# Expert tiles in the order of sequence groups, and the last layer's sums placed among the tiles

## The chip, the core and the metric

The program runs on one core of a Trainium2 chip. The core's engines work side by side, each through its own list of instructions in order, and wait for one another by semaphores: TensorE (PE) multiplies matrices, VectorE (DVE) and ScalarE (ACT) work element by element, GpSimd (POOL) does small arithmetic and the indirect transfers, and SyncE (SP) issues most transfers. Sixteen DMA engines move the data. The metric is the device time of one execution in microseconds (us).

## The reference, cut to what matters

A stream `x` of 16 sequences with 512 tokens of 128 features goes through four residual steps: softmax attention, a mixture of experts, linear attention, and the same mixture again.

```python
x = x + attention_a(layernorm(x))     # softmax attention, 8 heads
x = x + ffn(layernorm(x))
x = x + attention_b(layernorm(x))     # linear attention, running sums
x = x + ffn(layernorm(x))

def ffn(x):                           # 8 experts, 176 hidden units, 2 experts a token
    scores = softmax(x @ gate_w.T)
    topk_w, topk_idx = top_k(scores, 2)           # weights then made to sum to one
    for e in range(8):
        g, u = split(x @ w1[e])
        out += combine[:, e] * ((silu(g) * u) @ w2[e])
```

The reference works out every expert for every token and weighs most of them with zero. The kernel works out only the two that a token chose.

## The kernel before, in words

Four phases follow one another, with a barrier of all engines between them: attention with the first routing, the first expert layer (names beginning with `f`, built by `expert_phase` with `layer` 0), linear attention with the second routing (names beginning with `b`), and the second expert layer (`layer` 1, which also has `out`).

**Routing.** `Route` picks two experts for each token, one or two sequences at a time (a group; `GROUPS` has the sizes: eleven groups in the first layer, nine in the second: 2, 2, 2, 2, 2, 2, 2, 1, 1 sequences). For each choice it finds the row in `sorted_rows`, a buffer in HBM in which each expert has a region of its own, and POOL scatters the normalised tokens there (`gpsimd_scatter`, L489, 128 tokens a scatter). Within a region the rows are in the order of the tokens. When all groups are placed, `vector_tables` (L425 to 458) works out on VectorE which 256 rows each of the 71 tiles takes and of which expert: the tables `tile_row` and `tile_expert`. It counts the tiles of each expert, adds up those of the lower experts, and so tile 0 and those behind it belong to expert 0, then come expert 1's, and so on. `sync_end` (L240) waits for this table, then writes 256 padding rows behind each expert's last row (eight stores, L246, each with its row read into a register first), and waits for these and for the last scatters. Then comes the barrier.

**Tiles.** A tile is 256 rows of one expert; unused tiles read padding. The engines go through them in a pipeline of steps `s`. SP, for each tile `i`, reads the row number and asks for the rows (`load_rows`, L1134, 132 KB, eight buffers: it waits until tile `i - 8` is stored), then reads the expert and asks for the weights (`load_weights`, L1142, 312 KB, four buffers: it waits until tile `i - 4` has gone through its last product). TensorE transposes the rows (`f_turned`, L1175), multiplies by the first weights (`f_main`, L1185, and `f_rest`, L1189), by the second (`f_y`) and transposes back (`f_back`). ScalarE copies and applies silu; VectorE multiplies (`product_main` L1255, `product_last` L1261) and weighs the result (`scale`, L1271, into `f_y_rows`, four buffers). POOL scatters these rows to the places of their tokens in `token_rows` (`store`, L1298, two scatters a tile), a buffer in HBM with one half for each of a token's two choices.

**Sums.** Each sequence of `x` needs its two halves of `token_rows` added. The first layer's sums are made in the linear phase. The last layer's come behind all tiles: SP waits until the last tiles are stored, loads a sequence's pair (`f_pair`, L1156, two transfers of 256 KB, three buffers), POOL adds the two (`f_added`, L1309), VectorE adds them to `x_all` (L1275), and SP stores that sequence to `out` (L1161, L1166).

## Time and profile before

| | |
|---|---|
| three runs | 1441.98 us in the middle, 1418.71 to 1443.33 |
| profiled execution | 1438.27 us |
| its span, first to last instruction | 1436.5 us |
| busy share of PE, DVE, ACT, POOL | 80%, 60%, 53%, 51% |
| attention phase ends | 680 us |
| tiles of the first expert layer | 681 to 882 us |
| linear phase ends | 1187 us |
| tiles of the last layer | 1187 to 1390 us |
| sums of the last layer | 1390 us to the end |

The shares of the whole span mean little here, since each phase has its own limit. The rows in a later section are read by stage: which engine works without a pause, what the others wait for, and how long before its use a transfer is asked for. A row of the timeline has the start in us, the duration, the engine and line, what it writes and reads, how many instructions are merged into it, and in brackets how long its engine sat idle before it and what ended that. SPq means the issue of a transfer by SP; the transfer itself lands later.

### The profile page before, as it was taken

How to read it: one execution, taken by the hardware profiler on the slowest of the kernel's cores; microseconds unless marked ns; L12 is line 12 of the kernel's file. 1: busy time of each engine (PE TensorE's matmuls, PEld its weight loads, DVE VectorE, ACT ScalarE, POOL GpSimd, SP SyncE). 2: the span in 40 equal slices, each digit the busy share in tenths (PEclk: the TensorE clock that was granted, in tenths of full speed). 3: DMA queues.
4: the chain of work that ended last, by engine and by line, in shares of the span. 5: the costliest groups of instructions: out<-in, count | busy, mean ns of one | idle time of the engine just before them, and what ended most of it. 6: DMA issues, size and time to landing. Idle time of an engine off the chain costs nothing. (4 is left out here: it accounts for less than half of the span.)

```text
span 1436.5 us, 22713 instructions
## 1 busy us (share of the span) xinstructions
PE 1144.3 (80%) x5928; PEld 696.6 (48%) x5928; DVE 856.5 (60%) x2489; ACT 756.9 (53%) x1712; POOL 725.8 (51%) x912
## 2 busy tenths in 40 slices
PE   1889988898989888881899993898888607999940
PEld 0333333333333333330788883665556406888830
DVE  1677777777777787514344443899888633444422
ACT  1267767676767676540455552556655304555520
POOL 3211234343333362224477775238888774777764
PEclk9999989999989899755899997899999758999985
DMA  4335353243323333101677774212211126777748
GB/s 153 58 51 117 49 117 76 58 68 59 69 56 65 60 75 62 23 16 62 193 218 224 225 220 125 71 45 67 68 33 43 40 83 184 217 221 225 216 156 273
DMA packets 106319, 159.51 MB, mean 111 GB/s; under 512 B 23557, under 2 KB 54938, under 8 KB 106192
## 3 DMA queue, kind: packets, MB, share of 16 engines
q1 hardware_dynamic: 88912, 123.93, 34.0%
q0 software_dynamic: 17280, 34.13, 7.3%
q8 instruction: 50, 0.82, 0.2%
q14 instruction: 77, 0.63, 0.2%
HBM read 91.05 MB, written 47.26 MB: 96 GB/s over the span
## 5 line engine op out<-in xcount | busy, mean ns | idle before, releaser
L927 DVE TENSOR_REDUCE a_neg_max<-a_max 128x1 f32<-128x512 f32 x512 | 338.9, 682 | 116.3 <-PE a_max L685 113.2
L843 ACT ACTIVATE a_probs<-a_score 128x512 f32<-128x512 f32 x512 | 295.9, 596 | 136.4 <-PE a_score L708 134.4
L1298 POOL DMA_INDIRECT token_rows<-f_y_rows,f_rows x284 | 279.1, 983 | 137.2 <-issue 89.2
L708 PE MATMUL a_score<-q_stack,k_stack 64*128 64x512 f32 x512 | 237.2, 516 | 19.7 <-ACT a_probs L843 18.9
L685 PE MATMUL a_max<-k_stack,q_stack 64*128 64x512 f32 x512 | 235.4, 517 | 5.0 <-DMA k_stack<-a_k_lo 4.1
L1255 DVE TENSOR_TENSOR f_act<-f_silu,f_main 128x256 f32<-128x256 f32 x142 | 59.7, 421 | 232.6 <-ACT f_silu L1228 232.6
L708 PEld LDWEIGHTS a_score<-q_stack,k_stack 64*128 64x128 f32 x512 | 94.6, 207 | 190.6 <-ACT a_probs L843 142.1
L720 PE MATMUL a_pv<-a_probs,a_v_ones 128*32 128x512 f32 x1024 | 162.8, 710 | 0.2
L489 POOL DMA_INDIRECT sorted_rows<-a_r_rows,a_r_places x128 | 124.2, 970 | 65.0 <-issue 35.5
L1185 PE MATMUL f_main<-f_x_turned,f_weights 128*128 128x256 f32 x568 | 148.8, 385 | 0.0
L489 POOL DMA_INDIRECT sorted_rows<-b_r_rows,b_r_places x128 | 129.4, 1011 | 37.3 <-issue 37.0
L1175 PE MATMUL f_turned<-ident,f_rows 128*128 128x128 f32 x284 | 56.3, 281 | 64.5 <-DMA f_rows<-sorted_rows 64.5
L1239 ACT COPY f_y_columns<-f_y 128x256 f32<-128x256 f32 x142 | 52.8, 372 | 101.3 <-PE f_y L1198 101.3
L685 PEld LDWEIGHTS a_max<-k_stack,q_stack 64*128 64x128 f32 x512 | 94.9, 207 | 16.8 <-DVE a_neg_max L927 9.7
L1185 PEld LDWEIGHTS f_main<-f_x_turned,f_weights 128*128 128x128 f32 x568 | 98.6, 194 | 7.8
L1223 ACT COPY f_x_turned<-f_turned 128x256 f32<-128x256 f32 x142 | 53.6, 378 | 75.9 <-PE f_turned L1175 75.7
L472 POOL TENSOR_TENSOR a_r_shifted<-a_r_moments,a_r_eps 128x4 f32<-128x4 f32 x16 | 3.2, 199 | 168.9 <-DVE a_r_moments L338 168.9
L1228 ACT ACTIVATE f_silu<-f_main 128x256 f32<-128x256 f32 x142 | 54.4, 383 | 62.7 <-PE f_main L1185 62.7
L1189 PE MATMUL f_rest<-f_x_turned,f_weights 128*112 128x256 f32 x284 | 85.8, 384 | 0.0
L1196 PE MATMUL f_y<-f_act,f_weights 128*128 128x256 f32 x284 | 85.2, 382 | 0.0
L1198 PE MATMUL f_y<-f_rest_act,f_weights 128*128 128x256 f32 x284 | 84.5, 379 | 0.0
L1175 PEld LDWEIGHTS f_turned<-ident,f_rows 128*128 128x128 f32 x284 | 39.2, 143 | 82.8 <-DMA f_rows<-sorted_rows 69.9
(280 smaller groups left out, 2069.2 us busy)
## 6 DMA issues: line engine op xcount, KB each, us to landing
f_weights<-packs SPq DMA_DIRECT2D x142, 312.0 KB, 3.1
f_rows<-sorted_rows SPq DMA_DIRECT2D x142, 132.0 KB, 2.7
q_stack<-a_q_hi SPq DMA_DIRECT2D x64, 128.0 KB
k_stack<-a_k_hi SPq DMA_DIRECT2D x64, 128.0 KB
b_pair<-token_rows SPq DMA_DIRECT2D x32, 256.0 KB, 3.0
f_pair<-token_rows SPq DMA_DIRECT2D x32, 256.0 KB, 3.8
token_rows<-f_y_rows,f_rows POOLq DMA_INDIRECT x284, 3.1
x_all<-in_x SPq DMA_DIRECT2D x16, 256.0 KB, 5.5
```

The costliest lines, as they stand in the source:

```text
L489: pool.indirect_dma_start(out=self.dispatch.sorted_rows[:, :], out_offset=bass.IndirectOffsetOnAxis(ap=self.places[k][i][:, c:c + 1], axis=0),
L685: pe.matmul(max_ps[j % 3][:, :], stacked_head(q_stack, q, h)[:, c * P:(c + 1) * P], stacked_head(k_stack, q, h), start=True, stop=True).th ...
L708: pe.matmul(score_ps[i % 2][:, :], stacked_head(k_stack, q, h)[:, c * P:(c + 1) * P], stacked_head(q_stack, q, h), start=True, stop=True). ...
L720: pe.matmul(pv_ps[32 * side:32 * side + 32, :], v_ones[q][:, c, h, :], probs[i % (2 * BURST)][:, :], start=(c == 0), stop=(c == CH - 1)).t ...
L843: act.activation(probs[i % (2 * BURST)][:, :], score_ps[i % 2][:, :], ACT.Exp, scale=HEAD ** -0.5)\
L927: dve.tensor_reduce(neg_max[:, h, c:c + 1], max_ps[j % 3][:, :], AX.X, ALU.max, negate=True)\
L1175: last = pe.transpose(turned_ps[i % 2][:, c * P:(c + 1) * P], rows[i % ROW_BUFFERS][:, c, 0:D], ident[:, :])
L1185: last = pe.matmul(main_ps[i % 2][:, half, :], w[:, half * MAIN:(half + 1) * MAIN], x, start=True, stop=True)
L1189: pe.matmul(rest_ps[0:BLOCK3, :], w[:, 2 * MAIN:AT_DOWN], x, start=True, stop=True)\
L1196: pe.matmul(y_ps[:, :], w[:, AT_DOWN:AT_DOWN + D], act_f[i % 2][:, :], start=True, stop=False)
L1198: pe.matmul(y_ps[:, :], w[:, AT_DOWN + D:PACK], rest_f[i % 2][:, :], start=False, stop=True)\
L1298: pool.indirect_dma_start(out=dispatch.token_rows[:, :], out_offset=bass.IndirectOffsetOnAxis(ap=rows[n][:, c, AT_ID:AT_ID + 1].bitcast(U3 ...
```

## The change

**The tables.** Tiles are put in the order of the group of sequences to which their first row belongs, and by expert within a group. For each group and expert the new `vector_tables` rounds the rows so far up to whole tiles (adding 2 to the power of 31, which in float32 leaves multiples of 256), takes the differences, and adds up what comes before. Each partition now stands for one tile, so that the result is a column; `tensor_tables` has TensorE transpose it, and VectorE copies it into the tables, which are one row now. `sync_end` waits for the first step alone before the padding, and for the finished tables at its end.

**The sums.** A sequence's rows lie in tiles that come before a known number: `tiles_until(b)`, four for each sequence up to the end of its group, and seven. The last layer therefore loads and adds a sequence behind that tile, among the others: SP loads the pair at `summed_behind(b) - 2`, VectorE adds both halves straight into `x_all`, one in a step and one in the next, and ACT, not SP, issues the store two steps behind the first add. POOL adds nothing any more. The number of tiles, what each holds, and the buffers of rows and weights stay as they are.

```diff
@@ sync_end
-        sp.wait_ge(self.tables, self.TABLE_STEPS)
+        sp.wait_ge(self.tables, 1)
...
         for g in range(len(self.groups.sizes), len(self.groups.sizes) + self.buffers):
             sp.wait_ge(d.scattered[self.buffer(g)], self.scattered_before(g))
+        sp.wait_ge(self.tables_copied, 1)
@@ vector_tables
...
+        step(1, dve.tensor_copy(self.pad_row[:, :], self.next_row[:, count, :]))
+        step(2, dve.tensor_tensor(self.tokens_of[:, :, :], self.next_row[:, 1:count + 1, :], per_group(d.region[:, :]),
+                                  ALU.subtract))
+        step(3, dve.tensor_scalar(self.over[:, :, :], self.tokens_of[:, :, :], (SLOTS - 1) / 2, ROUNDED_TO_SLOTS,
+                                  ALU.add, ALU.add))
...
+        step(6, dve.tensor_tensor(self.lower_parts[:, :, :, :],
+                                  d.below[:, :, :].unsqueeze(1).to_broadcast([P, count, EXPERTS, EXPERTS]),
+                                  self.started[:, :, :].unsqueeze(2).to_broadcast([P, count, EXPERTS, EXPERTS]),
+                                  ALU.mult))
...
+        dve.wait_ge(self.tables_turned, 1)
+        dve.tensor_copy(d.tile_expert[:, :], self.small_ps[0:1, P:P + TILES])
+        dve.tensor_copy(d.tile_row[:, :], self.small_ps[0:1, 0:TILES]).then_inc(self.tables_copied, 1)
+
+    def tensor_tables(self, pe):
+
+        pe.wait_ge(self.tables, self.TABLE_STEPS + 1)
+        pe.transpose(self.small_ps[0:1, 0:P], self.tile_place[:, 0:1], self.ident[:, :])
+        pe.transpose(self.small_ps[0:1, P:2 * P], self.tile_place[:, 1:2], self.ident[:, :])\
+            .then_inc(self.tables_turned, 1)
@@ expert_phase
+    SUM_LAG, LOAD_AHEAD, STORE_LAG = 10, 2, 2
...
+        def tiles_until(b):
+
+            g = groups.of[b]
+            return CHOICES * CH * P // SLOTS * (groups.first[g] + groups.sizes[g]) + EXPERTS - 1
+
+        def summed_behind(b):
+
+            return tiles_until(b) + SUM_LAG + 2 * (b - groups.first[groups.of[b]])
@@ expert_phase, sync
-            for n in range(ROW_BUFFERS):
-                sp.wait_ge(rows_stored[n], stored_before(LAST_USE[n] + ROW_BUFFERS))
-            for b in range(SEQS if out is not None else 0):
-                n = b % SUM_BUFFERS
-                at_least(sp, summed, b - SUM_BUFFERS + 1)
+            def load_pair(b):
+                n, end = b % SUM_BUFFERS, tiles_until(b)
+                for j in range(end - ROW_BUFFERS, end):
+                    sp.wait_ge(rows_stored[j % ROW_BUFFERS], stored_before(j + ROW_BUFFERS))
+                at_least(sp, x_done, b - SUM_BUFFERS + 1)
...
+            for i in range(TILES):
+                load_rows(i)
+                load_weights(i)
+                for b in range(SEQS if out is not None else 0):
+                    if summed_behind(b) - LOAD_AHEAD == i:
+                        load_pair(b)
...
+            for b in range(SEQS if out is not None else 0):
+                if summed_behind(b) - LOAD_AHEAD >= TILES:
+                    load_pair(b)
@@ expert_phase, scalar
+            def store(b):
+                act.wait_ge(x_done, b + 1)
+                act.dma_start(out[b].rearrange("(p c) d -> p c d", c=CH), x_all[:, b, :, :]).then_inc(stored, 16)
+
             for s in range(TILES + 2):
+                for b in range(SEQS if out is not None else 0):
+                    if summed_behind(b) + STORE_LAG == s:
+                        store(b)
@@ expert_phase, vector
+                dve.tensor_tensor(x_all[:, b, :, :], x_all[:, b, :, :], pair[n][:, k, :, :], ALU.add)\
+                    .then_inc((first_added, x_done)[k], 1)
...
+                for b in range(SEQS if out is not None else 0):
+                    if s - 1 <= summed_behind(b) <= s:
+                        add(b, s - summed_behind(b))
@@ expert_phase, gpsimd
-            def add_pair(b):
...
-                pool.tensor_tensor(added[b % 2][:, :, :], pair[n][:, 0, :, :], pair[n][:, 1, :, :], ALU.add)\
-                    .then_inc(summed, 1)
```

The first place is SP's queue in the last layer, at the tile behind whose weights the first pair is loaded. Before (L1142 are weights, L1132 reads a row number into a register, L1134 asks for the rows):

```order
L1142 DMA f_weights<-packs 128x624
L1132 TENSOR_LOAD d_tile_row
L1132 ISA x2
L1134 ISA
L1134 DMA f_rows<-sorted_rows 128x264
```

The same place in the change (the lines are now L1189, L1179 and L1181, and L1199 is a pair):

```order
L1189 DMA f_weights<-packs 128x624
L1199 DMA f_pair<-token_rows 128x512 x2
L1179 TENSOR_LOAD d_tile_row
L1179 ISA x2
L1181 ISA
L1181 DMA f_rows<-sorted_rows 128x264
```

Two transfers of a pair, and the waits that they carry, now stand between a tile's weights and the next tile's rows; this happens at twelve of the 71 tiles.

The second place is the end of SP's queue. Before, behind the last weights:

```order
L1142 DMA f_weights<-packs 128x624
L1156 DMA f_pair<-token_rows 128x512 x6
L1161 DMA out<-x_all 128x512
L1156 DMA f_pair<-token_rows 128x512 x2
L1161 DMA out<-x_all 128x512
```

and so on through all sixteen sequences. In the change the queue ends with this:

```order
L1187 TENSOR_LOAD d_tile_expert
L1187 ISA x2
L1189 ISA
L1189 DMA f_weights<-packs 128x624
L1199 DMA f_pair<-token_rows 128x512 x8
```

Eight transfers, four sequences, are left behind the last weights, and no store to `out` is in SP's queue any more.

The third place is VectorE's queue among the tiles (L1314 is `product_main`, L1330 `scale`, L1320 `product_last`, L1339 the new add):

```order
L1314 TENSOR_TENSOR f_act<-f_silu,f_main 128x256
L1330 TENSOR_TENSOR f_y_rows<-f_back,f_rows 128x256
L1320 TENSOR_TENSOR f_rest_act<-f_silu_rest,f_rest 48x256
L1339 TENSOR_TENSOR x_all<-x_all,f_pair 128x512
L1314 TENSOR_TENSOR f_act<-f_silu,f_main 128x256
```

Before, the three products followed one another alone, and the sixteen adds stood at the end of the queue; now one add follows `product_last` in each of two consecutive steps.

## Rows read from the trace of the kernel before

**Rows 1.** The page's first line.
```profile
span 1436.5 us, 22713 instructions
```

**Rows 2.** Stretches: us; busy of PE, PEld, DVE, ACT, POOL; PEclk, DMA share, GB/s.
```profile
1187.00:1196.00 9.00, 3.89 (x13) 2.91 (x14) 0.82 (x3) 2.49 (x5) 0.00 (x0) 0.52 0.53 151
1255.00:1370.00 115.00, 114.92 (x618) 97.11 (x617) 47.40 (x132) 62.25 (x177) 85.50 (x88) 1.00 0.74 220
1398.00:1430.00 32.00, 0.00 (x0) 0.00 (x0) 9.02 (x14) 0.00 (x0) 16.53 (x13) 0.50 0.93 309
```

**Rows 3.** Timeline of one tile of the last layer: start, us, engine, idle before.
```profile
1371.83 0.40 DVE L1261 TENSOR_TENSOR f_rest_act<-f_silu_rest,f_rest 48x256 f32<-48x256 f32 x1
...
1372.06 0.38 PE L1175 MATMUL f_turned<-ident,f_rows 128*128 128x128 f32 x2
...
1373.14 0.59 PE L1189 MATMUL f_rest<-f_x_turned,f_weights 128*112 128x256 f32 x2
...
1373.76 0.42 DVE L1255 TENSOR_TENSOR f_act<-f_silu,f_main 128x256 f32<-128x256 f32 x1 [1.52 <-ACT f_silu L1228]
```

**Rows 4.** Timeline, SP: rows of tiles 63, 64, 65 are asked for.
```profile
1352.41 0.34 SPq L1134 DMA_DIRECT2D f_rows<-sorted_rows  x1
...
1356.26 0.34 SPq L1134 DMA_DIRECT2D f_rows<-sorted_rows  x1
...
1358.81 0.34 SPq L1134 DMA_DIRECT2D f_rows<-sorted_rows  x1
```

**Rows 5.** Timeline, PE: tiles 63, 64, 65 begin (the first transposes).
```profile
1356.16 0.38 PE L1175 MATMUL f_turned<-ident,f_rows 128*128 128x128 f32 x2
...
1358.77 0.38 PE L1175 MATMUL f_turned<-ident,f_rows 128*128 128x128 f32 x2
...
1361.60 0.44 PE L1175 MATMUL f_turned<-ident,f_rows 128*128 128x128 f32 x2
```

**Rows 6.** The tile `f_rows` over the last layer: issue to landing.
```profile
DMA to landing us min/median/max: 2.2/3.0/4.1
```

**Rows 7.** Timeline from the last tile's last store to the end.
```profile
1388.02 0.98 POOL L1298 DMA_INDIRECT token_rows<-f_y_rows,f_rows  x1 [0.30 <-issue]
...
1390.26 2.71 SPq L1156 DMA_DIRECT2D f_pair<-token_rows  x6
...
1393.64 1.26 POOL L1309 TENSOR_TENSOR f_added<-f_pair 128x512 f32<-128x512 f32 x1 [4.64 <-DMA f_pair<-token_rows]
...
1395.65 0.34 SPq L1161 DMA_DIRECT2D out<-x_all  x1
...
1396.04 0.92 SPq L1156 DMA_DIRECT2D f_pair<-token_rows  x2
...
1432.26 0.69 DVE L1275 TENSOR_TENSOR x_all<-x_all,f_added 128x512 f32<-128x512 f32 x1 [1.99 <-POOL f_added L1309]
```

**Rows 8.** Timeline of the end of the attention phase.
```profile
661.75 0.17 DVE L433 CAST a_r_pad_row<-a_r_next_row 128x8 int32<-128x8 f32 x1
...
667.89 0.20 DVE L458 TENSOR_SCALAR d_tile_row<-a_r_within 128x71 int32<-128x71 f32 x1
...
669.27 8.37 SPq L246 DMA_DIRECT2D sorted_rows<-d_pad  x8
...
672.11 0.96 POOL L489 DMA_INDIRECT sorted_rows<-a_r_rows,a_r_places  x1 [0.30 <-issue]
...
680.41 0.55 DVE L1279 MEMSET f_rest_act<- 128x256 f32 x2 [12.33 <-PEq L1829]
```

**Rows 9.** Timeline of the end of the linear phase.
```profile
1162.80 8.10 SPq L246 DMA_DIRECT2D sorted_rows<-d_pad  x8
...
1182.51 0.96 POOL L489 DMA_INDIRECT sorted_rows<-b_r_rows,b_r_places  x1 [0.30 <-issue]
...
1187.22 0.55 DVE L1279 MEMSET f_rest_act<- 128x256 f32 x2 [25.23 <-PEq L1829]
```

**Rows 10.** Timeline, linear phase: a scatter beside an add of two SBUF inputs.
```profile
1045.28 0.95 DVE L1571 TENSOR_TENSOR b_sums<-b_parts 128x768 f32<-128x768 f32 x1
...
1045.35 1.80 POOL L489 DMA_INDIRECT sorted_rows<-b_r_rows,b_r_places  x1 [0.16 <-issue]
...
1047.45 0.96 POOL L489 DMA_INDIRECT sorted_rows<-b_r_rows,b_r_places  x1 [0.30 <-issue]
```

**Rows 11.** Timeline, PE: the first tiles of the last layer.
```profile
1193.28 1.91 PE L1185 MATMUL f_main<-f_x_turned,f_weights 128*128 128x256 f32 x4
...
1195.94 1.03 PE L1185 MATMUL f_main<-f_x_turned,f_weights 128*128 128x256 f32 x4
```

More of the change, by code:

```diff
@@ L394, in vector_choose @@
             at_least(dve, self.ranked, g * self.RANK_STEPS)
-            last = dve.tensor_tensor(r["row"], rank[:, 1:n + 1, :], per_chunk(self.next_row[i]), ALU.add)
+            last = dve.tensor_tensor(r["row"], rank[:, 1:n + 1, :], per_chunk(self.next_row[:, g, :]), ALU.add)
         if step == 18:
@@ L425, in vector_tables @@
     def vector_tables(self, dve):
-        d, end = self.dispatch, self.next_row[len(self.groups.sizes) % 2]
+        d, count = self.dispatch, len(self.groups.sizes)
         def step(n, instruction):
@@ L438, in vector_tables @@
-        step(3, dve.tensor_reduce(self.tiles_of[:, :], self.full[:, :, :], AX.X, ALU.add))
-        dve.tensor_reduce(self.all_tiles[:, :], self.tiles_of[:, :], AX.X, ALU.add)
-        step(4, dve.tensor_tensor(self.earlier_tiles[:, :, :], d.below[:, :, :],
-                                  self.tiles_of[:, :].unsqueeze(1).to_broadcast([P, EXPERTS, EXPERTS]), ALU.mult))
-        step(5, dve.tensor_reduce(self.first_tile[:, :], self.earlier_tiles[:, :, :], AX.X, ALU.add))
-        numbers = d.tile[:, :].unsqueeze(2).to_broadcast([P, TILES, EXPERTS])
@@ new lines, in vector_tables @@
+        step(3, dve.tensor_scalar(self.over[:, :, :], self.tokens_of[:, :, :], (SLOTS - 1) / 2, ROUNDED_TO_SLOTS,
+                                  ALU.add, ALU.add))
+        step(4, dve.tensor_scalar(self.ends[:, 1:count + 1, :], self.over[:, :, :], ROUNDED_TO_SLOTS, None,
+                                  ALU.subtract))
+        dve.tensor_reduce(self.total[:, :], self.ends[:, :, :], AX.X, ALU.add)
+        dve.tensor_tensor(self.ends_at[:, :, :], self.ends[:, 0:count, :], per_group(d.region[:, :]), ALU.add)
@@ new lines, in vector_tables @@
+        step(5, dve.tensor_tensor(self.started[:, :, :], self.ends[:, 1:count + 1, :], self.ends[:, 0:count, :],
+                                  ALU.subtract))
+        step(6, dve.tensor_tensor(self.lower_parts[:, :, :, :],
+                                  d.below[:, :, :].unsqueeze(1).to_broadcast([P, count, EXPERTS, EXPERTS]),
+                                  self.started[:, :, :].unsqueeze(2).to_broadcast([P, count, EXPERTS, EXPERTS]),
+                                  ALU.mult))
+        step(7, dve.tensor_reduce(self.lower[:, :, :], self.lower_parts[:, :, :, :], AX.X, ALU.add))
@@ new lines, in vector_tables @@
+        step(8, dve.tensor_tensor(self.start[:, :, :], self.lower[:, :, :],
+                                  self.total[:, 0:count].unsqueeze(2).to_broadcast([P, count, EXPERTS]), ALU.add))
+        dve.tensor_tensor(self.first_row[:, :, :], self.ends_at[:, :, :], self.start[:, :, :], ALU.subtract)
+        step(9, dve.tensor_scalar(self.begun[:, :, :], self.start[:, :, :], d.tile_start[:, :], None, ALU.is_le))
+        step(10, dve.tensor_reduce(self.begun_count[:, :], self.begun[:, :, :].rearrange("p g e -> p (g e)"), AX.X,
+                                   ALU.add))
@@ L1248, in _ @@
                     copy_y(s - 2)
+            for b in range(SEQS if out is not None else 0):
+                if summed_behind(b) + STORE_LAG >= TILES + 2:
+                    store(b)
         @block.vector
@@ L1288, in _ @@
                     product_last(s - 1)
+                for b in range(SEQS if out is not None else 0):
+                    if s - 1 <= summed_behind(b) <= s:
+                        add(b, s - summed_behind(b))
             for b in range(SEQS if out is not None else 0):
-                add(b)
+                for k in range(CHOICES):
+                    if summed_behind(b) + k >= TILES + 3:
+                        add(b, k)
         @block.gpsimd
```

133 lines of the change are left out of this document (64 added, 69 removed).

## The prediction

> **What bounds the kernel now.** I began with the stages. The span ends at 1436.5 us [rows 1]; the profiled execution took 1438.27 us, so 1.77 us lie outside it, and the median of the three runs shown is 1441.98, 0.3% above that execution. The two stages that the change aims at are the last: the 71 tiles of the last layer (1187 to 1390) and the sums behind them (to the end). In the tiles TensorE is busy 114.92 of 115.00 us at full granted clock [rows 2]; a tile takes 2.60 us, read from first transpose to first transpose [rows 5]. So TensorE sets the pace, but three others run close behind it. POOL spends 2 x (0.98 + 0.30) = 2.56 us a tile on its two scatters [rows 7]. The DMA engines are busy 74% at 220 GB/s, against 93% at 309 GB/s while the sums run [rows 2]. And SP: it asks for a tile's rows at 1352.41 and TensorE begins that tile at 1356.16, 3.75 us later [rows 4, 5], while such a load lands 2.2 to 4.1, in the middle 3.0 us after its issue [rows 6]. That leaves 0.75 us. The reader should keep this number: the order of SP's queue is what a load among the tiles must not disturb.
>
> Next I read the end. The last scatter begins at 1388.02; SP asks for the first pairs at 1390.26, POOL begins the first sum at 1393.64, and from there 16 sums follow until VectorE's last add ends at 1432.26 + 0.69 = 1432.95 [rows 7]. All of these 46 us are exposed: TensorE has no instruction there [rows 2].
>
> **Step 1: the tail (-37.9 us).** `summed_behind(b)` gives 25, 27, 33, 35, 41, 43, 49, 51, 57, 59, 65, 67 for the first twelve sequences and 73, 75, 77, 81 for the last four, and a load is issued two tiles earlier. So twelve loads stand among the tiles, and four behind the last weights. Of these four, three wait for stores that end before the last tile's, and VectorE adds them while POOL still scatters; what is left behind the last scatter is sequence 15 alone. Its pair is asked for at 1390.26 as now, and has landed by 1393.64 at the latest (now six loads go out together, then only two). Two adds of 0.69 us with 0.05 us between them (SP's gap between the end of one issue, 1395.65 + 0.34, and the next, 1396.04 [rows 7]) end at 1395.07. From VectorE's last add to the end of the span it is now 1436.5 - 1432.95 = 3.55 us, for the output's store. ACT issues that store instead of SP; nothing before shows ACT issuing one, so I take SP's. New end: 1398.6, a gain of 37.9 us. POOL's 16 sums of 1.26 us go entirely.
>
> **Step 2: the end of the attention phase (-3.6 us), of the linear phase (0).** SP now waits for the whole table (done at 667.89 + 0.20) before it reads the pad rows and issues eight pad stores, from 669.27 over 8.37 us; the next phase begins at 680.41 [rows 8]. With the wait lowered to the first step, the pad row of 661.75, the stores run some 6 us earlier, and end before the scatters do. Then the last scatter, at 672.11, is what is late: behind the linear phase's last scatter the next phase began 1187.22 - 1182.51 = 4.71 us later [rows 9], so here at 676.8. Gain: 3.6 us. In the linear phase the pad stores are out by 1170.9 and the scatters end the phase already [rows 9], so nothing is gained. The new table has 16 steps instead of 13, two transposes and two copies behind them. It may take 8 us from 661.9 (the old one took 6.2 [rows 8]) and still end under the scatters; without that cover each us more would count.
>
> **Step 3: what twelve loads cost among the tiles (+8.4 us).** Each stands between a tile's weights and the next tile's rows. It adds nine waits, all met already since the rows of eight tiles further on have waited for the same stores, at no more than 0.05 us each, and two issues of 0.92 us together [rows 7]: 1.4 us in which the next rows are not asked for. Behind those rows TensorE waits, and nothing else covers it than the 0.75 us. One place in the trace shows what such a delay does: SP asked for tile 64's rows 3.85 us after tile 63's instead of 2.60, 1.25 us late. Tile 64 still began on time, 2.51 us behind its issue; tile 65 began 0.23 us late [rows 4, 5]. So a late issue lands faster, because the weights in front of it have gone by, and 1.25 us cost about 0.25, not 0.5. For 1.4 us I take 0.4. But a pair also puts 512 KB in front of the rows: 1.7 us of transfer at 309 GB/s. Lower bound: it fits into the gap that SP's delay makes and the loss is 0.25 x 12 = 3 us, or nothing if the looser pace that a stall leaves covers the next load. Upper bound: the whole 1.4 + 1.7 us less the 0.75, 2.3 x 12 = 28 us. The nearest row being tile 64's, I take 0.4 plus 0.3 for the transfer: 0.7 x 12 = 8.4 us.
>
> The other additions I cost at nothing. VectorE's two adds a sequence stand behind `product_last`, where it sits idle 1.52 us before the next product; 0.69 fits [rows 3, 7]. Their pair was asked for more than two tiles before. ACT's store waits for the second add, with the copy of the next tile's rows queued behind it. The add ends 0.74 us behind `f_rest_act` (1372.23), the issue takes 0.34, so that copy is at most 1.1 us late. What depends on it soonest is `f_rest` of a tile, which now begins 0.9 us behind `f_rest_act` [rows 3]: at most 0.2 x 12 = 2.4 us, inside the range. The order of the tiles alone changes no tile: each still holds 256 rows of one expert, and each loads its own weights now as before.
>
> One row speaks against the adds. In the linear phase a scatter of POOL that began 0.07 us into an add with two SBUF inputs took 1.80 us, a later one 0.96 [rows 10]. The products among the tiles now have one of their inputs in PSUM; the 24 adds have both in SBUF. That is the third rival. The Trainium skill (SBUF — State Buffer, section "Who interferes with whom") states it as a rule: a VectorE instruction with two SBUF inputs and a GpSimd instruction that reads SBUF exclude each other, and the later one waits. By that rule, the trace agrees.
>
> **Sum.** 1438.27 - 37.9 - 3.6 + 8.4 = 1405.2 us; I say 1405.
>
> **Rivals.**
> (a) The loads are hidden: SP's delay is made up and no tile starts late. For it: tile 64 on time. Against: tile 65, and TensorE without any idle time to give. 1438.27 - 41.5 = 1396.8.
> (b) The transfers fill up. By share, the tiles take 0.74; two pairs and two stores in eight tiles are 1.57 MB in 20.8 us, 75 GB/s, or 0.93 x 75 / 309 = 0.23 more: 0.97. For it: this is more than the sums reached alone. Against: it is still below one, and SP's issue, not bandwidth, delays the rows. At a loss of 15 to 28 us: 1412 to 1425. The Trainium skill (DMA: Bandwidth & Descriptors, section "Issuing engines are not separate DMA queues") says that a store issued by ACT shares the DMA engines with all others; it speaks for this one, and no run here shows it yet.
> (c) POOL becomes the bound. Each add holds a scatter for up to its 0.69 us [rows 7, 10]: 24 x 0.69 = 16.6, less POOL's margin of 0.04 us in 46 tiles, 1.8: 1396.8 + 14.8 = 1411.6. Against: only a scatter that begins within the add is held, and any stall of TensorE gives POOL the time back.
> (d) Slower than before: TensorE's clock. The last layer's first tiles run at a granted clock of 0.52 [rows 2], close to the lower of its two levels (1.2 of 2.4 GHz), and four matmuls of `f_main` take 1.91 us there against 1.03 [rows 11]. If the stalls by the loads brought this back, a tile would cost 2.60 x 1.91 / 1.03 - 2.60 = 2.2 us more; it takes (1441.98 x 1.02 - 1396.8) / 2.2 = 34 of the 46 tiles to be slower by over 2%. Against: tile 65's stall lies in a stretch whose granted clock is 1.00 [rows 2, 5].
>
> **Chances.** Forecast (1400 to 1412) 0.50; (a) 0.14; (b) 0.22; (c) 0.08; (d) 0.03; the rest, such as loads of changing experts' weights being dearer, 0.03. A change of 2% is about what a measurement of this kernel can tell from none: it lies at 1413 and 1471. Faster: the forecast, (a) and half of (c) less a little, 0.64; within: (b) and what is left, 0.32; slower: 0.04. The range runs from (a) less 3 us for the tail's own terms, 1394, to the top of (b), 1424.
>
> **What would show it.** Right: 1398.6 - 1390.26, some 8 us, between the asking for the last pair and the end; ends of the attention and linear phases equally far behind their last scatter; `f_pair` issues among the weights, and TensorE idle on `f_rows` right behind each, under a us, with tiles between at 2.60. Wrong: tiles behind a load that begin 2 us late, or all tiles slower (b); scatters of 1.3 us and more beside the adds, with VectorE waiting for stores (c); a granted clock under 1 in the tiles (d); a wait of VectorE for `f_pair`, which I have put at nothing.

## The result, and the profile after

The changed kernel takes 1405.18 us, the median of four runs (1400.9 to 1409.34); the kernel before took 1442.65 beside it, the median of four (1418.71 to 1444.65). The ratio that the comparison gives is 0.9865, with a 95% interval of 0.9819 to 0.9911: shorter, but by less than the 2% from which this study counts a kernel as faster. The comparison leaves out runs that it takes for disturbed, so its ratio lies above that of the two medians, 0.974. The time forecast, 1405, came out; the sections below show that it did so with one term too small and one stretch of the kernel that happened to be short.

The profiled execution of the changed kernel took 1400.9 us. The first line of its page:

```profile
span 1399.1 us, 22779 instructions
```

The busy time of each engine in three stretches of it: the beginning of the last layer (at 1175.1 us here, 1187 before), the tiles beside which sums run, and the end. They answer to [rows 2].

```profile
core 0: us, PE busy (x) PEld busy (x) DVE busy (x) ACT busy (x) POOL busy (x), PEclk, DMA share, GB/s
1175.00:1184.00 9.00, 3.74 (x11) 2.68 (x12) 0.67 (x3) 2.41 (x4) 0.00 (x0) 0.50 0.54 152
1232.00:1376.00 144.00, 132.76 (x693) 107.71 (x692) 67.50 (x173) 71.66 (x198) 97.22 (x100) 1.00 0.86 263
1390.00:1398.00 8.00, 0.00 (x0) 0.00 (x0) 1.38 (x2) 0.00 (x0) 0.00 (x0) 0.50 0.37 122
```

TensorE was busy 114.92 of 115.00 us in the tiles before; now it idles 11 of 144. The granted clock is 1.00 there as before, the higher of its two levels, so the lost time is idle time and not slow time; at the layer's beginning it is 0.50, as it was 0.52. The DMA share rose from 0.74 to 0.86. The end is short, and nothing of it is POOL's.

What TensorE waited for in these tiles, from the view of one tile, the turned rows, in the changed kernel (us, times):

```profile
engine op xcount: duration ns min/median/max, first and last start us, forms
L1224 PEld LDWEIGHTS f_turned<-ident,f_rows x102: 137/141/144, 1230.4 to 1376.3; 128*128 128x128 f32 x102
L1224 PE MATMUL f_turned<-ident,f_rows x102: 272/273/330, 1230.6 to 1376.4; 128*128 128x128 f32 x102
...
its engine sat idle before it (us, times) until:
  DMA f_rows<-sorted_rows: 31.1, 41
```

The 31.1 us count the idle time of TensorE's loader (20.0, 24 times) and of its matmuls (11.1, 17 times), which lie partly side by side; in the kernel before the same two together were 2.6, 7 times, from 1242 to 1375 us. In this stretch TensorE waits for rows and for nothing else.

The end of the changed kernel, in order of time (start, us, engine, line, operation; behind it the idle time before it and what ended it). It answers to [rows 7].

```profile
1388.77 1.02 POOL L1367 DMA_INDIRECT token_rows<-f_y_rows,f_rows  x1 [0.30 <-issue]
1391.38 0.79 SPq L1199 DMA_DIRECT2D f_pair<-token_rows  x2
1394.66 1.42 DVE L1339 TENSOR_TENSOR x_all<-x_all,f_pair 128x512 f32<-128x512 f32 x2 [5.73 <-DMA f_pair<-token_rows]
```

One sequence is left behind the last scatter: its pair asked for at 1391.38, added from 1394.66 to 1396.08, stored by 1399.1. From the beginning of the last scatter to the end it is 10.33 us, where it was 1436.5 - 1388.02 = 48.48.

The end of the attention phase, which answers to [rows 8]:

```profile
650.21 0.17 DVE L444 CAST a_r_pad_row<-a_r_next_row 128x8 int32<-128x8 f32 x1
...
651.49 8.16 SPq L249 DMA_DIRECT2D sorted_rows<-d_pad  x8
...
657.46 0.21 DVE L484 CAST d_tile_row<-a_work 1x71 int32<-1x71 f32 x1
...
660.54 0.96 POOL L522 DMA_INDIRECT sorted_rows<-a_r_rows,a_r_places  x1 [0.30 <-issue]
664.67 0.55 DVE L1343 MEMSET f_rest_act<- 128x256 f32 x2 [7.00 <-PEq L1893]
```

The pad stores begin 1.3 us behind the pad row, the table is ready 3 us ahead of the last scatter, and the next phase begins 4.13 us behind that scatter instead of 8.30.

With such rows every stage can be measured, in the two profiles of the kernel before (the second is the first experiment) and in that of the change. All in us; tiles run from the first transpose of tile 0 to that of tile 70.

| stage | before | before, again | after |
|---|---|---|---|
| start to last scatter of the attention phase | 672.11 | 658.24 | 660.54 |
| from there to the next phase | 8.30 | 8.19 | 4.13 |
| tiles of the first layer | 185.6 | 186.6 | 184.0 |
| linear phase, first add to last scatter | 290.4 | 295.5 | 295.1 |
| from there to the next phase | 4.71 | 4.72 | 4.73 |
| tiles of the last layer | 184.7 | 186.0 | 198.3 |
| last scatter of a tile to the end | 48.5 | 47.4 | 10.3 |

The three stages that the change touches give -4.2, +13.6 and -38.2, together -28.8 us against the first profile, and -4.1, +12.3 and -37.0, again -28.8, against the second (from unrounded times).

### The profile page after: what moved, and what is told of

Its sections match the earlier page's. It is cut to its first block and busy times, and to the rows that moved or that the text cites. A ratio compares the mean times of both kernels' runs of the same rounds, so it can differ in the third digit from the quotient of the medians.

```text
span 1399.1 us, 22779 instructions
## 1 busy us (share of the span) xinstructions
PE 1141.5 (82%) x5932; PEld 697.0 (50%) x5932; DVE 864.7 (62%) x2517; ACT 758.2 (54%) x1712; POOL 705.5 (50%) x897
## 5 line engine op out<-in xcount | busy, mean ns | idle before, releaser
L741 PE MATMUL a_score<-q_stack,k_stack 64*128 64x512 f32 x512 | 232.0, 505 | 20.0 <-ACT a_probs L877 19.4
L1314 DVE TENSOR_TENSOR f_act<-f_silu,f_main 128x256 f32<-128x256 f32 x142 | 59.7, 421 | 230.5 <-ACT f_silu L1277 230.5
L753 PE MATMUL a_pv<-a_probs,a_v_ones 128*32 128x512 f32 x1024 | 157.3, 686 | 0.2
L718 PEld LDWEIGHTS a_max<-k_stack,q_stack 64*128 64x128 f32 x512 | 95.0, 207 | 16.5 <-DVE a_neg_max L961 9.7
```

The costliest lines, as they stand in the source:

```text
L718: pe.matmul(max_ps[j % 3][:, :], stacked_head(q_stack, q, h)[:, c * P:(c + 1) * P], stacked_head(k_stack, q, h), start=True, stop=True).th ...
L741: pe.matmul(score_ps[i % 2][:, :], stacked_head(k_stack, q, h)[:, c * P:(c + 1) * P], stacked_head(q_stack, q, h), start=True, stop=True). ...
L753: pe.matmul(pv_ps[32 * side:32 * side + 32, :], v_ones[q][:, c, h, :], probs[i % (2 * BURST)][:, :], start=(c == 0), stop=(c == CH - 1)).t ...
```

## Experiments

### What varies without the change

The kernel before, unchanged, once more (e1).

> The kernel before, unchanged, for a second profile. Between the two profiles the attention phase's last scatter moved from 672.11 to 660.54 us and the linear phase (first combining add to last scatter) from 290.4 to 295.1, though the change touches no instruction there. Theory A, these differ from run to run: this profile shows other lengths than 672.1 and 290.4, by several us, for the same program. Theory B, the change made them: 672 and 290 again, within 1 us. The last layer's tiles (first transpose of tile 0 to that of tile 70) 184.7 us by both, last store to end of span 48.5.

It took 1429.3 us, against 1438.27 of the first profile, with the attention phase 13.9 us shorter and the linear phase 5.0 longer: theory A. The same stretch of the attention phase in the two profiles of the same program, first the one shown at the beginning:

```profile
560.00:640.00 80.00, 73.60 (x329) 28.59 (x327) 35.52 (x123) 46.86 (x95) 24.84 (x30) 0.72 0.13 30
```

and the second one:

```profile
560.00:640.00 80.00, 63.15 (x356) 26.99 (x356) 42.85 (x165) 50.98 (x104) 27.53 (x35) 0.92 0.13 30
```

In 80 us TensorE gets through 329 matmuls at a granted clock of 0.72 and 356 at 0.92. Over all fourteen profiles of this study the attention phase ended between 653 and 672 us: at 668.6 to 672.1 in three, where this stretch had 0.70 to 0.72 (the first of before, and e7 and e2 below, one with the old tables and one with the new), and at 653 to 663 in the eleven others, where it had 0.79 to 0.94. So the 11.6 us by which the attention phase was shorter in the changed kernel's profile are not the change's, and whole times are good to about 1% here; from now on I compare stages. The clock of this one stretch does not order the eleven: two ends at 653 us came with 0.81, one at 657 with 0.94.

For the linear phase the case is less clear. Of the four profiles with the old order of tiles three show 290.1 to 290.5 us and this one 295.5; the ten with the new order show 292.0 to 296.5. The old program can take the longer time too, but some of the 4.7 us between the profiles of before and after may be the change's. No run settles it.

### How much of the tail comes from running beside the tiles

All sums behind the tiles, the rest as changed (e2):

```
-    SUM_LAG, LOAD_AHEAD, STORE_LAG = 10, 2, 2
+    SUM_LAG, LOAD_AHEAD, STORE_LAG = 100, 2, 2
```

> The changed kernel with SUM_LAG 100 in place of 10: all sixteen sums behind the last tile, everything else as changed (tables, order of tiles, VectorE's adds, ACT's stores). Theory A, the tiles are longer only because of what runs beside them: tiles back from 198.3 to 184.7 us (within 1), and the tail bounded by transfers, 16 x 768 KB at the 309 GB/s of the old tail = 41 us and some 8 around it, 45 to 50 us from the last store to the end as before; the time then differs from before by the end of the attention phase alone, 1442.7 - 4 = 1438, ratio 0.997. Theory B, the order of the tiles itself costs something: tiles stay over 190 us. Theory C, the attention phase's 11.6 us come from the change: ratio 0.989.

Tiles 185.2 us: the new order of the tiles costs nothing, only what runs beside them does. But the tail was 30.9 us and not 45 to 50: 1411.5 us, ratio 0.9831 (0.9756 to 0.9907). That is the same, within the intervals, as the whole change. So a large part of the gain does not need the overlap. Two rows of this run, the tail's busy times (columns as above) and the first sums in order of time:

```profile
1390.00:1412.00 22.00, 0.00 (x0) 0.00 (x0) 14.63 (x22) 0.00 (x0) 0.00 (x0) 0.50 1.00 364
```

```profile
1379.48 4.06 DVE L1339 TENSOR_TENSOR x_all<-x_all,f_pair 128x512 f32<-128x512 f32 x6
...
1386.13 1.42 DVE L1339 TENSOR_TENSOR x_all<-x_all,f_pair 128x512 f32<-128x512 f32 x2 [2.59 <-DMA f_pair<-token_rows]
1388.39 1.42 DVE L1339 TENSOR_TENSOR x_all<-x_all,f_pair 128x512 f32<-128x512 f32 x2 [0.83 <-DMA f_pair<-token_rows]
```

Three sequences are summed (six adds) before the last tile's stores are out, since a pair waits only for the stores of its own group's tiles; the kernel before waits for the last tile's first. And the transfers run at a share of 1.00 and 364 GB/s against 0.93 and 309 [rows 2].

To see what of this is the queue, the kernel before with its output stores on ACT, the sums as they were (e8):

```
-                if b >= 2:
-                    sp.wait_ge(x_done, b - 1)
-                    sp.dma_start(out[b - 2]...)
...
+            for b in range(SEQS if out is not None else 0):
+                act.wait_ge(x_done, b + 1)
+                act.dma_start(out[b]...)
```

> The kernel before with its output stores issued by ACT instead of SP, sums by POOL and VectorE as before. The run with all sums behind the tiles took 30.9 us from the last store of a tile to the end against 48.5 and 47.4 in the kernel before. Theory A, that comes from SP's queue (each pair load stands behind an output store that waits for its add): about 33 to 37 us here. Theory B, it comes from the two steps of a sum (1.26 us of POOL, then 0.69 of VectorE, through two buffers): 44 us or more here. Theory C, from starting the first sums while the last tiles still run: about 45 here, with a sum every 2.0 us or less in neither.

The tail was 45.1 us, theory B or C, and its busy times:

```profile
1378.00:1406.00 28.00, 0.00 (x0) 0.00 (x0) 9.83 (x13) 0.00 (x0) 16.99 (x13) 0.50 1.00 348
```

The tail with the stores on SP took 47.4 to 49.7 us in three profiles (the two above and e7 below), so SP's queue was worth 2.3 to 4.7 us: a sum every 2.26 us instead of 2.40 to 2.57 (from first add to last, 15 steps). It is not POOL that limits then, which is busy 17 of 28 us, but the transfers, at a share of 1.00. The other 14.2 us between 45.1 and 30.9 can be told from the rows: in e8 the first add follows the last scatter's beginning by 1375.13 - 1368.31 = 6.8 us, in e2 the fourth sum follows it by 1.4, 5.4 us sooner; three sums at 2.26 are already done, 6.8; and the other 12 steps take 2.09 us, 2.1 less. That makes 14.3. This division is read from the two traces; no run has early sums and POOL's adds together.

### What makes the tiles late

Where the lost time stands in the changed kernel: SP's issues around the first load,

```profile
1242.73 0.34 SPq L1189 DMA_DIRECT2D f_weights<-packs  x1
1243.38 0.81 SPq L1199 DMA_DIRECT2D f_pair<-token_rows  x2
1244.94 0.35 SPq L1181 DMA_DIRECT2D f_rows<-sorted_rows  x1
1246.05 0.35 SPq L1189 DMA_DIRECT2D f_weights<-packs  x1
...
1252.56 0.34 SPq L1181 DMA_DIRECT2D f_rows<-sorted_rows  x1
```

and TensorE's first transposes of tiles 25 to 29:

```profile
1244.99 0.38 PE L1224 MATMUL f_turned<-ident,f_rows 128*128 128x128 f32 x2
1248.46 0.44 PE L1224 MATMUL f_turned<-ident,f_rows 128*128 128x128 f32 x2 [0.70 <-DMA f_rows<-sorted_rows]
1251.12 0.38 PE L1224 MATMUL f_turned<-ident,f_rows 128*128 128x128 f32 x2
1253.72 0.38 PE L1224 MATMUL f_turned<-ident,f_rows 128*128 128x128 f32 x2
1257.05 0.44 PE L1224 MATMUL f_turned<-ident,f_rows 128*128 128x128 f32 x2 [0.57 <-DMA f_rows<-sorted_rows]
```

Without a load SP asks for rows 1.10 us behind a tile's weights; with one 2.21 (1242.73 to 1244.94). Tile 26's rows are so asked for as tile 25 begins, 2.65 us ahead of their turn instead of 3.75, and the tile is 0.87 late. Tile 29 is another kind: its rows were asked for at 1252.56, the usual 3.75 us ahead, and it is 0.74 late. Just before, at 1251.93, ACT had issued an output store. Four edits take these causes apart.

The pair loads moved to ACT, at the end of the step in which SP had them (e3):

```
-                for b in range(SEQS if out is not None else 0):
-                    if summed_behind(b) - LOAD_AHEAD == i:
-                        load_pair(b)
...
             for s in range(TILES + 2):
...
+                for b in range(SEQS if out is not None else 0):
+                    if summed_behind(b) - LOAD_AHEAD == s:
+                        load_pair(b)
```

> The changed kernel with the pair loads moved from SP's queue to ACT's (behind copy_y of the same step); bytes, waits and times of asking nearly the same. Theory A, the tiles lose because SP asks for the next rows later: the stalls on the rows vanish, tiles fall from 198.3 to about 190 us or less, while ACT's own steps show up as late copies (12 x 1 us at most). Theory B, the transfers delay the rows, whoever asks: tiles stay at 196 to 201 us, TensorE still idle on f_rows behind each load. Theory C, ACT's chain has less to spare than SP's: tiles over 201 us, TensorE waiting for x_turned or y_columns instead of f_rows.

Tiles 198.4 us, as in the change; time 1403.31, ratio 0.9822 (0.9745 to 0.9899). By this, theory B: SP's rows now go out on time and still land late. ACT's issue of the first pair and its copies around it:

```profile
1239.39 0.83 ACTq L1280 DMA_DIRECT2D f_pair<-token_rows  x2
1240.32 0.37 ACT L1255 COPY f_x_turned<-f_turned 128x256 f32<-128x256 f32 x1 [0.84 <-DMA token_rows<-f_y_rows,f_rows]
```

SP asked for tile 26's rows at 1240.35, 1.15 us ahead of tile 25's beginning as usual, right behind these two transfers, and the tile began at 1244.61, 0.51 late. ACT's copy was 0.95 us late, which moved nothing.

The pair loads at a quarter of their bytes, on SP (e4):

```
-                    sp.dma_start(pair[n][:, k, :, :], ...)
+                    sp.dma_start(pair[n][:, k, 0:1, :], ...[:, 0:1, :])
```

> The changed kernel with each pair load cut to the first of its four chunks (leaves three quarters of the pairs out; the adds read that chunk four times, so VectorE's work stays): as many issues and waits, a quarter of the bytes. Theory A, SP's issue time delays the rows: tiles within 2 us of 198.3. Theory B, the bytes delay them: a third or less of the loss is left, tiles 185 to 190 us. In between, by how much of the 13.6 us is left, each has its share.

Tiles 197.8 us: theory A. TensorE's idle time on rows, counted as above, was 26.2 us against 31.1. Taken alone, each of these two runs would name one cause and exclude the other. Together they say that with either one left the loss stays.

The output stores behind the tiles (e6):

```
-    SUM_LAG, LOAD_AHEAD, STORE_LAG = 10, 2, 2
+    SUM_LAG, LOAD_AHEAD, STORE_LAG = 10, 2, 100
```

> The changed kernel with STORE_LAG 100: all output stores behind the tiles, loads and adds as changed. Theory A, the late tiles 29, 37, 45, 53 and 61 (0.09 to 1.24 us each, 3.75 together) come from the stores in front of their rows: they go, and the tiles fall from 198.3 to 194 or 195 us. Theory B, they come from the adds or loads: tiles stay within 1 us of 198.3. The tail grows by about 4.2 MB at the 364 GB/s of the run with all sums behind, some 11 us, to about 20.

None of tiles 29, 37, 45, 53 and 61 is late any more, as by theory A: a store issued by ACT delays the rows that SP asks for behind it. But the tiles fell only to 196.5, since others were late (24, 48 and 56 by 1.0, 1.1 and 2.0 us). These three, which stand behind loads, were as late (1.4, 1.3 and 1.8) in e10 below, whose tiles are those of the change and took 201.2 us. So one and the same tile code differs by about 3 us between executions (the kernel before's took 184.7, 186.0 and, in e8, 187.2), the stores are worth 1.8 to 4.7 us by these runs, and what differs by less, as e3 and e4 from the change, says no more than that the loss stays. The tail was 13.0 us, not 20: nine of the sixteen stores were issued before the last scatter began.

So three things lie in front of the rows (a load's issues, its bytes, the stores), and taking one away leaves the others to use up the same 0.75 us. The next edit leaves all of them and raises what there is to use up. SP asks for weights when the output product four tiles back is done, and the next rows stand behind those weights (e5):

```
-    WEIGHT_BUFFERS, OUT_BUFFERS, SUM_BUFFERS = 4, 4, 3
+    WEIGHT_BUFFERS, OUT_BUFFERS, SUM_BUFFERS = 6, 4, 3
```

> The changed kernel with six buffers of weights instead of four, nothing else: SP may ask for a tile's weights two tiles sooner, and so for the rows behind them, about 9 us ahead of their tile instead of 3.75. Theory A, the loss of 13.6 us in the tiles is only that the rows have 0.75 us to spare, so that any load or store in front of them shows: tiles 183 to 187 us, TensorE's waits on f_rows (31 us in 1230 to 1378 by both rows) nearly gone, the time some 12 us under the changed kernel's, near 1392. Theory B, the transfers as a whole are too many: tiles stay over 194 us however early they are asked for, DMA share about 0.86. Theory C, something else on ACT or VectorE is late: 188 to 194 us with waits on x_turned, y_columns or f_act instead.

Tiles 194.0 us, time 1391.37, ratio 0.9707 (0.9614 to 0.98). A third of the loss is gone, by the numbers between theory A and B. Tile by tile, what is gone stood mostly behind the first stores (3.8 us late together in the change, 0.0 here); the twelve tiles right behind a load are 8.1 us late as against 8.2, and their rows were asked for hardly sooner: 2.9 us ahead of their turn in the middle, 2.8 in the change, and not 9. (A tile's turn is the beginning of the tile before it plus 2.60 us.) The waits of SP in this run (line, what ended them, us in all, times, longest):

```profile
SPq L1181 <- DMA token_rows<-f_y_rows,f_rows: 5.5, 11, 1.7
SPq L1199 <- DMA token_rows<-f_y_rows,f_rows: 0.3, 1, 0.3
```

Now it is the buffers of rows: the load of a tile's rows waits for the stores of the tile eight back. And between such waits SP issues without a pause, 2.22 us a tile:

```profile
1304.74 0.35 SPq L1181 DMA_DIRECT2D f_rows<-sorted_rows  x1
1305.85 0.35 SPq L1189 DMA_DIRECT2D f_weights<-packs  x1
1306.96 0.34 SPq L1181 DMA_DIRECT2D f_rows<-sorted_rows  x1
```

The same edit in the kernel before, as a control (e7):

> The kernel before with six buffers of weights instead of four. The control for the same edit in the changed kernel. If the rows' 0.75 us of slack cost something there too, the 2.8 to 4.1 us of late tiles go: tiles 182 to 183 us instead of 184.7 to 186.0. If the rows wait for something else (the stores eight tiles back), nothing moves. Tail 48.5 as before.

Tiles 185.4: nothing gained. From tile 4 to tile 69 none was late, but the first three lost 2.1 us and the last 1.3, so both expectations hold in part. Without the edit the tiles between lose 2.3 to 3.5 us in the three other profiles with these tiles, and the ends 0.6 to 2.0, so the edit may save some 2 or 3 us of its own among the tiles, which the ends take back here. The tiles behind loads in e5 show nothing of it.

Both, loads on ACT and six buffers of weights (e9):

> Both edits together: pair loads on ACT's queue and six buffers of weights. Apart they left 198.4 and 194.0 us of tiles. With six buffers SP's own issues were what was left: 1.10 us for the rows and 1.10 for the weights of each tile, 2.2 of 2.60, and 1.1 more behind each pair, which it makes up at 0.4 us a tile, too slowly for two pairs in eight tiles. Theory A (two causes, each enough to stall: SP's issue time, and transfers in front of rows that have 0.75 us to spare): here both are gone, tiles 185 to 188 us, time near 1384. Theory B (the transfers as a whole, share 0.90): tiles 191 to 195 us, time as with six buffers alone, 1391. Theory C (ACT): late copies of x_turned, 188 to 191.

Tiles 193.2 us, time 1393.23, ratio 0.9689 (0.9604 to 0.9774): by the numbers theory B, the transfers as a whole. But SP waited 28 times, 23.6 us from 1230 to 1360 us, for the stores eight tiles back, so this run had not given the rows more lead than e5. Twelve buffers of rows beside it (e11):

```
-ROW_BUFFERS = 8
+ROW_BUFFERS = 12
```

> The kernel of the run before but one with twelve buffers of rows instead of eight as well. With six buffers of weights alone, SP's load of rows waited 11 times, 5.5 us together, up to 1.7 us, for the stores of the tile eight back. Theory A, that wait still makes rows late: tiles 1 to 3 us shorter than with eight buffers. Theory B, it only keeps SP from running further ahead: no difference within 1 us.

Here the run before but one is e9, with both edits. Tiles 186.1 us (time 1397.57, ratio 0.9759, 0.9676 to 0.9842), 7.1 less than in e9: theory A, and more than it said. From 1230 to 1360 us TensorE did not wait for rows once: they were asked for 8.6 to 10.7 us ahead of their turn from tile 20 on. What was left is ACT: its pair loads and stores hold back its copies, and TensorE's `f_rest` waited 4.8 us for VectorE's product.

Last, the two sizes alone, all loads where the change put them (e12):

> The changed kernel with six buffers of weights and twelve of rows, pair loads on SP as in the change. With the loads on ACT these two sizes brought the tiles to 186.1 us. Theory A, only the lead counts, with which rows are asked for: SP has 8 x 2.2 + 2 x 1.1 = 19.8 us of issues in the 20.8 us of eight tiles, just enough, and a pair's 1.1 us is covered by a lead of 5 us and more: tiles 185 to 188 us, and no queue needs to be moved. Theory B, SP's issues are too dense to win the lead back after two pairs: tiles 190 to 194 us, as with six buffers of weights and eight of rows (194.0). The time: 1405 less 8 to 12, 1385 to 1397, ratio to before about 0.97.

Tiles 184.4 us: the loss is gone, with the same loads and stores beside the same tiles. Time 1390.14 (six runs, 1380.82 to 1394.65), ratio 0.9659 (0.9609 to 0.9709): the best version of this study by its tiles, while the ratios of e5 and e9 lie within its interval. Busy times of its tiles:

```profile
1230.00:1360.00 130.00, 129.28 (x688) 108.23 (x686) 67.83 (x174) 69.62 (x197) 96.55 (x98) 1.00 0.92 285
```

and what the turned rows waited for in it:

```profile
  DVE x_all L1339: 8.2, 12
  DMA f_rows<-sorted_rows: 3.8, 9
  PE f_turned L1224: 0.8, 3
```

The DMA engines are busier than in the change (0.92, 285 GB/s, against 0.86, 263), and TensorE idles 0.7 of 130 us. So bandwidth was not the limit; it was used less because TensorE waited. SP around a load in this run, for comparison with the rows above:

```profile
1252.65 0.34 SPq L1189 DMA_DIRECT2D f_weights<-packs  x1
1253.42 0.84 SPq L1199 DMA_DIRECT2D f_pair<-token_rows  x2
1255.02 0.35 SPq L1181 DMA_DIRECT2D f_rows<-sorted_rows  x1
1256.13 0.35 SPq L1189 DMA_DIRECT2D f_weights<-packs  x1
```

and the tile whose rows are asked for at 1255.02:

```profile
1259.12 0.38 PE L1224 MATMUL f_turned<-ident,f_rows 128*128 128x128 f32 x2
```

The load takes about the same time out of SP's queue, 2.37 us from weights to rows against 2.21. But these are tile 34's rows, asked for 4.1 us ahead of its beginning at 1259.12, and it is on time. Over all twelve tiles behind a load the rows are asked for 2.9 to 7.7 us ahead of their turn, 3.9 in the middle, and these tiles are 1.7 us late together. The lead is 8.9 us before the first load and down to 2.9 to 3.8 at the last four of the twelve, which are late by 0.1 to 0.5: little of the reserve was left. Twelve buffers of rows with four of weights were not tried. ACT's copies wait for the second add before each store (8.2 us, 12 times), and no tile is late by it.

### The end of the attention phase

The old wait of the routing's end (e10):

```
-        sp.wait_ge(self.tables, 1)
+        sp.wait_ge(self.tables, self.TABLE_STEPS + 1)
```

> The changed kernel with the old wait at the end of the routing: SP reads the pad rows only when the whole table (now 16 steps) is done. By the forecast's step 2 the next phase then begins behind the pad stores again: in the changed kernel the table's vector work ended at 656.63, 3.9 us before the last scatter; the stores would begin some 1.2 us behind it, and as before the phase ends 11.1 us behind the first of them. So from the last scatter of the attention phase to the next phase's first memset 8.0 to 9.5 us instead of 4.13. If the early wait is not what shortens it, 4.1 again. The linear phase's 4.7 us: as now, or up to 2 us more. Tiles and tail unchanged (198, 10.3).

The rows that answer to those shown above:

```profile
653.08 0.17 DVE L444 CAST a_r_pad_row<-a_r_next_row 128x8 int32<-128x8 f32 x1
...
660.69 8.20 SPq L249 DMA_DIRECT2D sorted_rows<-d_pad  x8
...
663.44 0.96 POOL L522 DMA_INDIRECT sorted_rows<-a_r_rows,a_r_places  x1 [0.30 <-issue]
671.67 0.55 DVE L1343 MEMSET f_rest_act<- 128x256 f32 x2 [11.12 <-PEq L1893]
```

The next phase begins 8.23 us behind the last scatter instead of 4.13, and the linear phase ends as before, 4.72 us behind its own. The early wait alone is worth 4.1 us at the first place and nothing at the second. Tiles 201.2 and tail 10.1: the change's tiles, measured a second time, are 198 to 201.

## Why the prediction was right, and where it was not

**Step 1, the tail: right.** -37.9 forecast, -38.2 measured (48.48 to 10.33); the last pair waited for its stores a little longer (asked for 2.6 us behind the last scatter's beginning instead of 2.2), and the way from asking to the end took 7.7 us where I had 8.3. What the sum did not tell: e2 shows that about 17 of the 38 us come without the overlap, from starting the first sums before the last tile's stores are out and from freeing SP's queue. I had taken the old tail's 309 GB/s and SP's order as given; with the transfers as fast as they go (364 GB/s) the same sums take 30.9 us behind the tiles. Against that version the overlap gained 20.6 us in the tail and lost 13.1 in the tiles: 7.5 us (4.5 with the 201.2 us of e10), where 37.9 - 8.4 = 29.5 stood in the sum against the old tail.

**Step 2: right.** -3.6 forecast, -4.2 measured, and e10 undoes exactly that. The new table took 7.5 us from the pad row (650.21 to 657.67), within the 8 that I allowed. Linear phase 0, as said.

**Step 3: the term that was too small.** 8.4 us forecast, 13.6 measured (12.3 against the second profile, 16.5 with the 201.2 us of e10). In the profile of the change the part that I had costed, a load's delay of the next tile's rows, came out: a load took 1.1 us of SP's queue by the rows above where I had 1.4, and the twelve tiles right behind one are 8.2 us late together, 0.7 each, as I had it. The step that failed is "the other additions I cost at nothing": for ACT's stores I counted the 0.34 us of issue and the wait, and not that 256 KB then lie in front of rows with 0.75 us to spare. The tiles behind the first store of each group are 3.8 us late, those behind the second 1.4; e6 shows the first five on time, although it gained only 1.8 us in all. How the loss divides is not fixed, though: in e10 the tiles behind loads are 13.4 us late and those behind the first stores 1.6, so there 0.7 us a load was too little too. Rival (b) had these stores, but as bandwidth that fills up; e12 runs at a share of 0.92 without loss, so (b) falls as a mechanism, although the loss, 13.6 and 16.5 us in two executions, comes to the lower end of its 15 to 28.

The number that I told the reader to keep, 0.75 us, was the right one. The inference from it was too narrow: I asked what SP's order does to it, and any transfer in front of the rows does the same. e3 and e4 show it from both sides, e12 from the slack's own.

**Rival (a)**, loads hidden: not in the change; it is what e12 makes of it (184.4 us in the tiles). **Rival (c)**, POOL held by the adds: the rule holds and the price does not. A scatter behind an add in the changed kernel, and the add:

```profile
1247.69 0.68 DVE L1339 TENSOR_TENSOR x_all<-x_all,f_pair 128x512 f32<-128x512 f32 x1
1248.22 1.01 POOL L1367 DMA_INDIRECT token_rows<-f_y_rows,f_rows  x1 [0.33 <-issue]
```

It begins 0.53 us into the add, as 21 of the 22 do that begin inside one (the other began 0.01 us into it and took 0.98), and takes 1.01 us instead of 0.98. In e11, where ACT's delays shift the adds, it can begin sooner:

```profile
1290.49 0.68 DVE L1339 TENSOR_TENSOR x_all<-x_all,f_pair 128x512 f32<-128x512 f32 x1
1290.59 1.44 POOL L1367 DMA_INDIRECT token_rows<-f_y_rows,f_rows  x1 [0.30 <-DVE f_y_rows L1330]
```

Begun 0.10 us into the add it takes 1.44. A scatter ends about 1.5 us behind the beginning of an add that it meets, so the price is 0.5 us at most and 0.03 in the place where the change put the adds. The Trainium skill (SBUF — State Buffer, section "Who interferes with whom") has the later instruction wait for the earlier one. The trace agrees that it waits, but not for its whole length: 0.68 of add and 0.98 of scatter one after the other would be 1.66 us from the add's beginning, not 1.54. **Rival (d)**: the granted clock was 1.00 in the tiles beside which sums run.

**The hit itself is partly luck.** The terms as measured, -28.8, put on the profiled 1438.27 give 1409.5, 8.6 above the 1400.9 of the profile after, mostly because the attention phase was 11.6 us shorter and the linear phase 4.7 longer than in the profile on which I based the sum. The first is not the change's; the second may be in part, and then the 0 of step 2 for that phase leaves out a cost inside it that no run isolates. My range, 1394 to 1424, held all four runs, but it had no term for such a shift of the base: over all comparisons the medians of before lay between 1429.5 and 1442.7. "Faster" had 0.64 and did not come: what I forecast as 2.6% against 1441.98 is 1.35% by the ratio, and 2.0% (28.8 of 1438.27) by the stages.

## What to carry to other kernels

Before work is put beside a loop that is bound by one engine, look for the transfer with the least lead in that loop and raise its lead first (here two more buffers of weights and four of rows, where the weights' buffers alone left the lead behind a load at 2.9 us); then what is put beside it cost little here, whichever of the two queues it stood in. Where taking away one cause of a stall at a time moves nothing, suspect one small reserve that several causes share, and enlarge the reserve instead. And ask of a serial tail what a better order would make of it where it stands, since that is the version that the overlap has to beat.

## What was not expected of the hardware

- The same sums moved at 309 GB/s (share 0.93) with loads and stores in SP's queue, 348 (1.00) with the stores issued by ACT, and 364 (1.00) in e2, where VectorE adds both rows. The Trainium skill (DMA: Bandwidth & Descriptors, section "Issuing engines are not separate DMA queues") says that a second issuing engine saves only the sequencer's time. Here SP's queue waited 21.9 us in the tail of the kernel before for VectorE's adds, ahead of the next loads, and in e8 18.1 us for POOL's sums instead; no run tells the time of issuing from these waits, so the trace neither bears the sentence out nor speaks against it. Why 348 becomes 364 was not tried.
- The attention phase of one and the same program ended at 658 or at 672 us, with a granted clock of 0.92 or 0.72 in its last stretch. What decides between them stays open.
- From the last scatter of the first layer's tiles to the linear phase's first add it took 9.1 to 9.3 us in the four profiles with the old order of tiles and 9.7 to 10.4 in the ten with the new one. No run was made for these 0.8 us.
